# Key steps of images 2 to 7: one ScalarE scaling of input differences in place of a VectorE subtraction per slot

## What was changed

A normalised image is gain times x plus a shift, so a difference of two of its blocks is gain times the difference of the raw blocks. The change makes the raw differences `x_steps` of images 2 to 7 once: VectorE those of 2 and 3 in the opening and of 6 in slot 1, GpSimd those of 4 and 5 between its small products of the opening and of 7 in slot 1. In the slot ScalarE scales them by the gain, between `exp_tile(b, 5)` and `exp_tile(b, 6)`, into the place where VectorE wrote its subtraction.

```diff
@@ -82,6 +82,7 @@
         chunk_max = sb("chunk_max", [P, BATCH, SQUARE], fp32r)
         inv_den = sb("inv_den", [P, BATCH, T])
 
+        x_steps = [sb(f"x_steps{z}", [P, HALF - P]) for z in range(2, BATCH)]
         unused = [sb(f"unused{u}", [P, HALF]) for u in range(2)]
         keyed = [sb(f"keyed{u}", [P, 2 * HALF]) for u in range(2)]
         q_first = sb("q_first", [P, PIXELS])
@@ -163,6 +164,8 @@
         k_hi_done = sem("k_hi_done")
         first_key_done = sem("first_key_done")
         first_steps_done = sem("first_steps_done")
+        x_steps_by_dve = sem("x_steps_by_dve")
+        x_steps_by_pool = sem("x_steps_by_pool")
         later_steps_done = sem("later_steps_done")
         key_hi_done = sem("key_hi_done")
         key_lo_done = sem("key_lo_done")
@@ -219,6 +222,9 @@
         SECOND_MEAN_COL = slice(2 * P + 1, 2 * P + 2)
         VAR_COL = slice(2 * P + 2, 2 * P + 3)
         LAST = BATCH - 1
+
+        DVE_STEPS = (2, 3, 6)
+        POOL_STEPS = (4, 5, 7)
 
         block = ctx.enter_context(nc.Block())
 
@@ -277,6 +283,11 @@
                 nc.gpsimd.tensor_tensor(keyed[s % 2][:, STEPS], keyed[s % 2][:, 0:HALF - P], keyed[s % 2][:, P:HALF],
                                         ALU.subtract).then_inc(first_steps_done, 1)
 
+            def steps_of_input(z):
+                pool.wait_ge(xT_loaded[z], DMA)
+                nc.gpsimd.tensor_tensor(x_steps[z - 2][:, :], x_T[z][:, 0:HALF - P], x_T[z][:, P:HALF],
+                                        ALU.subtract).then_inc(x_steps_by_pool, 1)
+
             def split_keys(s):
                 pool.wait_ge(key_hi_done, s + 1)
                 if s >= RING:
@@ -315,6 +326,8 @@
                 pool.wait_ge(max_done, j + 1)
                 nc.gpsimd.tensor_tensor(diag_max[:, j * P:(j + 1) * P], identity,
                                         chunk_max[:, 0, j:j + 1].bitcast(fp32).to_broadcast([P, P]), ALU.mult).then_inc(diag_done, 1)
+                if j in (1, 3):
+                    steps_of_input(4 + j // 2)
             first_steps(1)
             pool.wait_ge(values_done, 1)
             pool.wait_ge(bias_out_done, 1)
@@ -332,6 +345,8 @@
                 if exists(s):
                     rstd_of(s)
                 sum_probs(b - 1, T - 1)
+                if b == 1:
+                    steps_of_input(7)
                 for i in range(1, T - 2):
                     sum_probs(b, i)
                     if i == 3:
@@ -408,6 +423,16 @@
                     act.wait_ge(xn_done, s)
                 nc.scalar.activation(keyed[s % 2][:, FIRST_KEY], keyed[s % 2][:, HALF - P:HALF], ACT.Identity,
                                      bias=key_shift[:, 0:1]).then_inc(first_key_done, 1)
+
+            def scale_steps(s):
+                if s in DVE_STEPS:
+                    act.wait_ge(x_steps_by_dve, DVE_STEPS.index(s) + 1)
+                else:
+                    act.wait_ge(x_steps_by_pool, POOL_STEPS.index(s) + 1)
+                act.wait_ge(gain_done, s)
+                act.wait_ge(key_lo_done, s - 1)
+                nc.scalar.activation(keyed[s % 2][:, STEPS], x_steps[s - 2][:, :], ACT.Identity,
+                                     scale=gain_col[:, s:s + 1]).then_inc(later_steps_done, 1)
 
             def round_keys(s):
                 act.wait_ge(first_key_done, s + 1)
@@ -492,6 +517,7 @@
             normalise(2)
             exp_tile(0, 5)
             shift_first_key(2)
+            scale_steps(2)
             copy_values(1, misc[:, :])
             exp_tile(0, 6)
             exp_tile(0, 7)
@@ -518,6 +544,8 @@
                 if exists(s):
                     shift_first_key(s)
                 exp_tile(b, 5)
+                if exists(s):
+                    scale_steps(s)
                 exp_tile(b, 6)
                 exp_tile(b, 7)
                 if exists(s):
@@ -568,10 +596,10 @@
                                         bias_out[:, :].unsqueeze(1).unsqueeze(1).to_broadcast([P, 2, PAIRS, C]),
                                         ALU.add).then_inc(residual_done, 1)
 
-            def later_steps(s):
-                dve.wait_ge(xn_done, s)
-                nc.vector.tensor_tensor(keyed[s % 2][:, STEPS], keyed[s % 2][:, 0:HALF - P], keyed[s % 2][:, P:HALF],
-                                        ALU.subtract).then_inc(later_steps_done, 1)
+            def steps_of_input(z):
+                dve.wait_ge(xT_loaded[z], DMA)
+                nc.vector.tensor_tensor(x_steps[z - 2][:, :], x_T[z][:, 0:HALF - P], x_T[z][:, P:HALF],
+                                        ALU.subtract).then_inc(x_steps_by_dve, 1)
 
             def split_q(s, x_half, made_in):
                 half = slice(x_half * HALF, (x_half + 1) * HALF)
@@ -660,6 +688,8 @@
             dve.wait_ge(first_xn_done, 1)
             nc.vector.tensor_scalar(k_hi[0][:, :], keyed[0][:, 0:HALF], key_shift[:, 0:1], None,
                                     ALU.add).then_inc(k_first_hi_done, 1)
+            steps_of_input(2)
+            steps_of_input(3)
             add_eps(1, wide[:, HALF + 3:HALF + 4])
             dve.wait_ge(chunk_max_cleared, 1)
             for j in range(T):
@@ -679,8 +709,6 @@
                     copy_means(0)
                 if j == 4:
                     add_eps(2, misc[:, VAR_COL])
-                if j == 5:
-                    later_steps(2)
                 if j == 6:
                     add_bias(1, misc[:, :])
             turn_max(1)
@@ -695,11 +723,11 @@
                 if b >= 2:
                     divide(b - 2)
                     finish(b - 2)
+                else:
+                    steps_of_input(6)
                 reduce_chunk(p, 2, wide)
                 reduce_chunk(p, 3, wide)
                 reduce_chunk(p, 4, wide)
-                if exists(s):
-                    later_steps(s)
                 reduce_chunk(p, 5, wide)
                 turn_denominators(b - 1, misc)
                 reduce_chunk(p, 6, wide)
```

## The computation

```python
xn = group_norm(x, gamma, beta)            # per image and group of 8 channels
xf = xn.reshape(B, N, C)                   # B=8, N=1024, C=64
q, k, v = xf @ wq + bq, xf @ wk + bk, xf @ wv + bv
attn = softmax(einsum('bnc,bmc->bnm', q, k) * C**-0.5)
out = einsum('bnm,bmc->bnc', attn, v) @ wp + bp
return (xf + out).reshape(B, H, W, C)
```

## The kernel as it stood

| | before |
|---|---|
| median of 3 runs | 186.47 us (186.18 to 186.59) |
| profiled execution | 186.82 us, span 184.9 us |
| TensorE busy | 174.3 us (94%) |
| GpSimd busy | 143.1 us (77%) |
| VectorE busy | 135.2 us (73%) |
| ScalarE busy | 113.5 us (61%) |
| chain that ended last | PE 77%, DVE 13%, POOL 4%, ACT 3% |

### Profiler output for the unedited kernel

How to read it: one execution, slowest core, us unless ns; L and a number is a source line. 1 busy time by engine, 2 the same in 40 slices (tenths; PEclk the granted TensorE clock), 3 DMA queues, 4 the chain that set the end, 5 groups by cost and what they waited for, 6 DMA issues and landing times.

```text
span 184.9 us, 3211 instructions
## 1 busy us (share of the span) xinstructions
PE 174.3 (94%) x1208; PEld 91.7 (50%) x1208; DVE 135.2 (73%) x191; ACT 113.5 (61%) x180; POOL 143.1 (77%) x85
## 2 busy tenths in 40 slices
PE   7989979899898999999999999999999999999992
PEld 7857545434543565436634655356533654444432
DVE  3269776578688986897697778898688864719863
ACT  3478296694986379754987188717972574056500
POOL 4249659996899989998999989998999899970000
PEclk9999999999999999999999999999999999999998
DMA  6830000000000001000100010000100010001002
GB/s 117 280 142 4 0 0 0 2 5 2 0 0 4 2 8 51 4 0 2 57 4 2 2 60 0 0 2 20 40 0 1 4 57 0 2 5 57 0 31 82
DMA packets 3262, 4.84 MB, mean 26 GB/s; under 512 B 704, under 2 KB 1328, under 8 KB 3248
## 3 DMA queue, kind: packets, MB, share of 16 engines
q1 hardware_dynamic: 3248, 4.65, 7.8%
HBM read 2.49 MB, written 2.10 MB: 25 GB/s over the span
## 4 chain that ended last, share of the span: by engine, by line
PE 77%; DVE 13%; POOL 4%; ACT 3%; issue 1%; DVEq 0%; ACTq 0%; POOLq 0%
PE attn L858 28%; PE scores L803 24%; PE wide L781 11%; DVE chunk_max L587 11%; POOL prob_sum L296 4%; PE misc L875 4%; PE scores L881 4%; PE misc L866 2%; DVE keyed L573 1%; PE scores L760 1%; ACT probs L435 1%; DVE y_out L736 1%; ACT q_hi L370 1%; PE misc L747 1%; ACT keyed L393 0%
## 5 line engine op out<-in xcount | busy, mean ns | idle before, releaser
L296 POOL TENSOR_TENSOR prob_sum<-prob_sum,probs 128x1024 f32<-128x1024 f32 x42 | 99.9, 2378 | 4.2 <-ACT probs L435 0.2
L587 DVE TENSOR_REDUCE chunk_max<-wide 128x1 fp32r<-128x1024 f32 x60 | 73.1, 1218 | 28.2 <-PE wide L781 28.2
L435 ACT ACTIVATE probs<-scores 128x1024 f32<-128x1024 f32 x64 | 63.4, 1024 | 33.5 <-PE scores L803 33.0
L858 PE MATMUL attn<-probs,values 128*64 128x512 f32 x256 | 61.7, 603 | 0.0
L781 PE MATMUL wide<-k_hi,q_hi 64*128 64x512 f32 x120 | 28.6, 473 | 3.4 <-DVE chunk_max L587 3.1
L858 PEld LDWEIGHTS attn<-probs,values 128*64 128x64 f32 x256 | 15.8, 136 | 25.8 <-issue 23.3
L803 PE MATMUL scores<-q_hi,key_hi 64*128 64x512 f32 x128 | 26.7, 412 | 0.9 <-ACT probs L435 0.8
L803 PE MATMUL scores<-q_lo,key_hi 64*128 64x512 f32 x128 | 25.4, 390 | 0.0
L803 PE MATMUL scores<-q_hi,key_lo 64*128 64x512 f32 x128 | 25.4, 390 | 0.0
L781 PEld LDWEIGHTS wide<-k_hi,q_hi 64*128 64x128 f32 x120 | 11.2, 183 | 25.2 <-DVE chunk_max L587 17.8
L296 POOL TENSOR_TENSOR prob_sum<-probs 128x1024 f32<-128x1024 f32 x7 | 16.8, 2400 | 6.3 <-ACT probs L435 6.3
(11 more groups left out here) (117 smaller groups left out, 177.0 us busy)
## 6 DMA issues: line engine op xcount, KB each, us to landing
x_T<-in_x_turned_dram SPq DMA_DIRECT2D x8, 256.0 KB, 5.6
out_dram<-y_out SPq DMA_DIRECT2D x7, 256.0 KB, 2.0
out_dram<-y_out SPq DMA_DIRECT2D x2, 128.0 KB, 1.7
max_rows<-max_T SPq DMA_DIRECT2D x14, 4.0 KB
packed<-in_packed_dram SPq DMA_DIRECT2D x1, 192.0 KB, 3.9
packed<-in_packed_dram SPq DMA_DIRECT2D x1, 130.5 KB, 2.7
bp_all<-in_bp_dram SPq DMA_DIRECT2D x1, 32.0 KB, 3.9
beta_all<-in_beta_dram SPq DMA_DIRECT2D x1, 32.0 KB, 4.6
```

The costliest lines, as they stand in the source:

```text
L296: nc.gpsimd.tensor_tensor(prob_sum[b % 2][:, :], so_far[:, :], probs[i][:, :], ALU.add).then_inc(sum_done, 1)
L435: nc.scalar.activation(probs[i][:, :], scores[flip_of(b, i)][:, :], ACT.Exp, scale=SCALE).then_inc(exp_done, 1)
L587: nc.vector.reduce_max(chunk_max[:, p, j:j + 1], made_in[:, :], AX.X).then_inc(max_done, 1)
L858: product = nc.tensor.matmul(attn[x_half * C:(x_half + 1) * C, :], values[b][:, t * C:(t + 1) * C], probs[i][:, x_half * HALF:(x_half + 1) ...
```

## Forecast, written ahead of the run

TensorE was taken to bound the kernel where the change acts, busy 19.77 of 20.00 us in a later slot. The terms summed to between -0.65 and -0.25 us, giving 186.0 us, range 185.4 to 186.8.

## Timing with the edit

The edit saved 0.82% of the run time.

The kernel after takes 184.93 us (median of 20 runs, 184.18 to 187.05) against 186.53 us for the kernel before beside it (20 runs): ratio 0.9918, 95% interval 0.9896 to 0.9940, so faster by about 0.8%. The range given (185.4 to 186.8 us) lies above it. The longest runs of both kernels lie 2 to 4 us above the median, and the ratio leaves these out.

The account below looks back on a forecast made before the run.

Parts of the forecast that it names:

- Slots 2 to 4: VectorE's 1.94 us subtraction lies beside TensorE's work in slots 2 to 5; removing it moves the end by almost nothing.
- Slot 1: The 2.43 us subtraction is on the chain of waits; removing it can win TensorE's 0.65 us of idle time.
- The new subtraction of image 6 in slot 1: On VectorE at 47.1 us: costs nothing if ahead of GpSimd's subtraction; if it waits, TensorE loses about 0.4 us.
- ScalarE: Its new scaling, estimated at 0.65 us, falls into the 0.66 us wait for scores before tile 6 and costs nothing.
- The opening: The subtractions added before slot 1 fall into idle stretches of VectorE and GpSimd; no size was given.
- The sum: Slot 1's gain against the new image 6 subtraction there: a total change between -0.65 and -0.25 us.

## Review

### Why the prediction was wrong

The main cause of the gain: in the kernel before, VectorE's subtraction stood ahead of the reduction of chunk 5 and the turn of the denominators (its transpose of the softmax denominators into `den_T`), and TensorE waits for that turn before the group mean, a small product for the normalisation of image `b + 3`, in slots 1 to 4. Taking it away shortened these slots by 0.86, 0.32, 0.31 and 0.33 us, 1.82 us in all. Moving the subtraction behind the turn in the kernel before, with all else as it was, gave 184.86 us and slots within 0.03 us of those of the kernel after; putting a spare subtraction of the old form, its result unused, ahead of chunk 5 in the kernel after gave 186.84 us (ratio to before 1.0001, interval 0.9960 to 1.0043). That in slots 2 to 4 it was the turn, and neither the work nor the late reduction of chunk 5, is shown by slot 5: no group mean waits for the turn there, the subtraction stood in the same place, and the slot took 19.57 us with it and 19.56 us without. In slot 1, where the subtraction ended later, the chain runs through both, and their shares were not told apart.

- **Slots 2 to 4: wrong, and this is the step that failed.** It was said that the subtraction, 1.94 us in a later slot, lies beside TensorE's work in slots 2 to 5, because TensorE is busy for 19.77 of 20.00 us, so that removing it moves the end by almost nothing. Slots 2 to 4 gave 0.96 us together, more than slot 1; only slot 5 was as forecast. A busy share of 99% did not mean that nothing waited: in slot 2 the turn ended at 76.59 + 0.43 = 77.02 us, and the group mean began at 77.17 us; in the kernel after the same stretch of TensorE is 0.29 us shorter. The busy time of TensorE fell with it, from 19.77 to 19.52 us in that slot, with the same instructions, so 0.25 us of the "busy" time had been waiting. The Trainium skill, "Perfetto Trace Analysis", in its opening note, calls matmul busy time a bad metric for judging how close a kernel is to roofline, because matmuls are pipelined; here it was a bad one for finding a wait as well, with 19.77 us busy and a wait inside. The idle time ahead of one weight load, 0.91 us where its neighbours have 0.28 us, would have shown the wait.
- **Slot 1: the mechanism was right, the size too small.** The 0.65 us in which TensorE stood idle for the turned denominators was named as what the change can win at most. The slot gained 0.86 us, since the stream of products also runs without the break: the group mean took 0.07 us on the chain in place of 0.28 us.
- **The new subtraction of image 6 in slot 1: right in its better branch.** It was to cost nothing if VectorE went ahead of GpSimd's subtraction of image 7, and 0.4 us if not; which it would be was left open. VectorE went first, took 0.55 us, and the reduction behind it was not late. GpSimd's own subtraction took 1.37 us, not the 1.0 us named, and cost the slot nothing that shows.
- **ScalarE: right.** Its scaling was to fall into a wait of 0.66 us for scores. It was estimated at 0.65 us and took 0.63 us; ScalarE still waited 0.15 us for the scores behind it.
- **The opening: mostly right.** The subtractions added there were to fall into idle stretches. From the first variance to slot 1 it took 35.64 us before and 35.65 us after. The two of VectorE ran from 9.78 to 10.79 us, ahead of the variance that VectorE then waited for. They depend on the loads of images 2 and 3, though: in one of the three traces with this opening (that of the kernel after with a spare subtraction behind the turn) they waited 1.35 us for a load, and the first reduction came 5.64 us after the first variance where the other traces have 5.00 us. That the added subtractions come late in some runs is thus seen; how often, and whether the end moves with it, is not shown.

The sum named a gain of 0.25 to 0.65 us, all of it in slot 1. With 0.86 us for slot 1 and 0.96 us for slots 2 to 4 it is 1.82 us, and 186.47 - 1.82 = 184.65 us against 184.93 us measured.

### What to carry to other kernels

An instruction on an engine with spare time still delays everything behind it in that engine's program, so before calling it free, look for what comes next in the order and who waits for that; here moving one instruction behind the next two gave 0.9906 of the time, as much as the whole change with its 0.9918. On a pipelined TensorE a wait of some tenths hides in the busy time: compare the idle time ahead of each weight load with that of its neighbours, and compare like stretches, not busy shares.

### What the runs showed of the hardware

- A subtraction of 128 x 384 on VectorE with both inputs in SBUF took 0.55 us when GpSimd was between instructions, and up to 2.51 us beside GpSimd's sums; at 55.54 and 75.53 us in the kernel before, and at 75.06 us in the one with the spare subtraction ahead of chunk 5, it ended about 0.42 us after a sum. GpSimd's next instruction was held in turn: its remainder of the keys, behind that sum, took 1.59 us in slot 2 of the kernel before and 1.29 us in that of the kernel after, where no subtraction stood beside it. The Trainium skill, "SBUF — State Buffer", section "SBUF: two separate sides", says that a VectorE instruction with two SBUF inputs and a GpSimd instruction that reads SBUF take a shared pair of ports as an exclusive lock for a whole instruction. The times just given agree. So the cost of such an instruction depends on where GpSimd stands at that moment: ahead of chunk 5 in the kernel after, the same subtraction took 0.67 us in slot 1 and cost it 0.02 us, and took 2.46 us in slot 2 and cost it 0.84 us.
- Five filler products (ten records) on TensorE at 5 us took 1.31 us in one trace and 1.92 us in another, at a granted clock of 1.00 in both; why stays open. With the opening of the kernel before the first variance came at 7.33 us and, in the run with the moved subtraction, at 6.41 us; with that of the kernel after at 6.63, 6.31 and 7.15 us. So the span of one profile can differ by 0.7 us and more without any change, and slots are the safer thing to compare.
